# Adding the causal mask of a grouped-query attention stream on VectorE instead of on TensorE

### What is the reference?

```python
q = (hs @ wq.T).reshape(b, s, NH, HD).transpose(0, 2, 1, 3)
k = (hs @ wk.T).reshape(b, s, NKV, HD).transpose(0, 2, 1, 3)
...
q = _apply_rope(q, cos, sin)
k = _apply_rope(k, cos, sin)
scores = jnp.einsum('bhqd,bhkd->bhqk', q, k) / jnp.sqrt(jnp.float32(HD)).astype(hs.dtype)
causal = jnp.tril(jnp.ones((s, s), dtype=bool))
scores = jnp.where(causal[None, None], scores, jnp.finfo(scores.dtype).min)
probs = jax.nn.softmax(scores, axis=-1)
o = jnp.einsum('bhqk,bhkd->bhqd', probs, v)
o = o.transpose(0, 2, 1, 3).reshape(b, s, NH * HD)
return o @ wo.T
```

### What was edited?

For the units of the first stream the mask matmul is left out. The score matmul closes its accumulation group and announces the scores itself. VectorE then adds the bf16 mask to the diagonal block in PSUM, waits for its own addition with a new semaphore, and takes the maximum as before. The two later streams keep the matmul.

```diff
--- before.py
+++ after.py
@@ -181,7 +181,7 @@
         self.s_scores, self.s_max, self.s_exp = c.sem("scores"), c.sem("max"), c.sem("exp")
         self.s_fix, self.s_rcp, self.s_norm = c.sem("fix"), c.sem("rcp"), c.sem("norm")
         self.s_turned, self.s_pt_dve, self.s_pt_act = c.sem("turned"), c.sem("pt_dve"), c.sem("pt_act")
-        self.s_tick = c.sem("tick")
+        self.s_tick, self.s_mask = c.sem("tick"), c.sem("masked")
         self.s_pv, self.s_ot_hi, self.s_ot_lo = c.sem("pv"), c.sem("ot_hi"), c.sem("ot_lo")
 
     def step(self, u):
@@ -259,8 +259,12 @@
             if v >= len(self.SCORES):
 
                 pe.wait_ge(self.s_exp, v - len(self.SCORES) + 1)
-            pe.matmul(self.scores(v)[:, 0:n * P], q(h)[rows, i * P:(i + 1) * P], k(h)[rows, k0 * P:(k0 + n) * P],
-                      start=True, stop=False)
+            mm = pe.matmul(self.scores(v)[:, 0:n * P], q(h)[rows, i * P:(i + 1) * P], k(h)[rows, k0 * P:(k0 + n) * P],
+                      start=True, stop=u < self.first)
+            if u < self.first:
+                mm.then_inc(self.s_scores, 1)
+        if u < self.first:
+            return
         diag = i - k0
         for v in (u, u + 1):
             pe.matmul(self.scores(v)[:, diag * P:(diag + 1) * P], self.ident_b[:, :],
@@ -313,6 +317,11 @@
     def dve_max(self, dve, u):
         n = self.keys(u)[1]
         dve.wait_ge(self.s_scores, u + 1)
+        if u < self.first:
+            i, k0 = self.unit(u)[1], self.keys(u)[0]
+            diag = self.scores(u)[:, (i - k0) * P:(i - k0 + 1) * P]
+            dve.tensor_tensor(diag, diag, self.mask_lower[:, :], ALU.add).then_inc(self.s_mask, 1)
+            dve.wait_ge(self.s_mask, u + 1)
         dve.tensor_reduce(self.nmax[:, u % self.SMALL:u % self.SMALL + 1], self.scores(u)[:, 0:n * P], AX,
                           ALU.max, negate=True).then_inc(self.s_max, 1)
```

### Where does the old version spend its time?

How to read it: one execution, slowest core, us unless ns; L and a number is a source line. 1 busy time by engine, 2 the same in 40 slices (tenths; PEclk the granted TensorE clock), 3 DMA queues, 4 the chain that set the end, 5 groups by cost and what they waited for, 6 DMA issues and landing times. The chain is left out here.

```text
span 2699.5 us, 43538 instructions
## 1 busy us (share of the span) xinstructions
PE 2506.9 (93%) x14016; PEld 1591.7 (59%) x14016; DVE 1776.8 (66%) x4231; ACT 1222.2 (45%) x3459; POOL 837.9 (31%) x1250
## 2 busy tenths in 40 slices
PE   5589999999999999997999999999999987699997
PEld 3265656666666666664656556555555544588886
DVE  3457787878787877888477877868777785121222
ACT  1225444445444544445356656666665654111111
POOL 0044434434434444432133444443433332000000
PEclk8789999999999999997899999999999987799998
DMA  8622222222223222113232122221221102810111
GB/s 312 185 83 87 75 72 75 102 79 95 79 77 105 87 70 75 62 71 126 79 106 95 52 78 98 94 100 51 83 79 72 64 29 82 348 75 7 67 67 35
DMA packets 102930, 248.11 MB, mean 92 GB/s; under 512 B 19657, under 2 KB 23753, under 8 KB 97905
## 3 DMA queue, kind: packets, MB, share of 16 engines
q1 hardware_dynamic: 102624, 245.21, 25.4%
q10 hardware_dynamic: 80, 0.08, 0.0%
HBM read 164.98 MB, written 84.49 MB: 92 GB/s over the span
## 5 line engine op out<-in xcount | busy, mean ns | idle before, releaser
L376 POOL TENSOR_SCALAR att_w<-att_w,att_rs 128x128 f32<-128x128 f32 (+3 forms) x1024 | 683.9, 677 | 1276.6 <-DVE att_rs L329 1275.7
L363 ACT ACTIVATE att_w<-bank,att_nmax 128x128 f32<-128x128 f32 (+3 forms) x1024 | 540.7, 528 | 852.4 <-DVE att_nmax L316 846.0
L316 DVE TENSOR_REDUCE att_nmax<-bank 128x1 f32<-128x128 f32 (+3 forms) x1024 | 493.1, 482 | 400.2 <-PE bank L266 397.7
L278 PE MATMUL bank<-all_ident,att_w 128*128 128x128 f32 x2560 | 475.4, 287 | 13.9 <-ACT att_pt L346 8.7
L278 PEld LDWEIGHTS bank<-all_ident,att_w 128*128 128x128 f32 x2560 | 297.0, 144 | 243.9 <-issue 159.2
L711 DVE SCALAR_TENSOR_TENSOR att_lut_w<-att_eq,att_lut,att_lut_w 128x528 f32<-128x528 bf16 x480 | 416.4, 867 | 1.7
L346 ACT ACTIVATE att_pt<-bank 128x128 f32<-128x128 f32 (+3 forms) x768 | 319.6, 416 | 71.5 <-PE bank L278 70.9
L891 PE MATMUL bank<-mlp_h,mlp_w 128*128 128x512 f32 (+1 forms) x1056 | 248.1, 391 | 25.2 <-DMA mlp_w<-w_work 24.3
L262 PE MATMUL bank<-att_kt,att_qt 64*128 64x128 f32 (+3 forms) x1024 | 233.9, 491 | 11.1 <-ACT att_w L363 10.3
L262 PE MATMUL bank<-att_m_kt,att_m_qt 32*128 32x256 f32 (+3 forms) x1024 | 236.4, 492 | 6.2 <-ACT att_w L363 5.9
L891 PEld LDWEIGHTS bank<-mlp_h,mlp_w 128*128 128x128 f32 (+1 forms) x1056 | 196.7, 186 | 70.3 <-issue 26.0
(11 more groups left out here) (157 smaller groups left out, 3118.4 us busy)
## 6 DMA issues: line engine op xcount, KB each, us to landing
att_h<-h_work SPq DMA_DIRECT2D x16, 2048.0 KB, 8.0
att_x<-x_work SPq DMA_DIRECT2D x24, 1024.0 KB, 6.1
x_work<-att_x SPq DMA_DIRECT2D x24, 1024.0 KB, 4.6
h_work<-att_hh SPq DMA_DIRECT2D x48, 512.0 KB, 3.1
w_work<-att_lut_w SPq DMA_DIRECT2D x32, 528.0 KB, 3.1
mlp_w<-w_work SPq DMA_DIRECT2D x11, 1536.0 KB, 25.5
att_m_h<-h_work SPq DMA_DIRECT2D x8, 2048.0 KB, 8.0
mlp_h<-h_work SPq DMA_DIRECT2D x5, 2048.0 KB, 10.4
```

What stands on the lines that cost most here:

```text
L278: mm = pe.transpose(self.bank[self.TURNED[u % len(self.TURNED)]][:, to * P:(to + 1) * P], self.w[:, u % self.WR, m * P:(m + 1) * P], self. ...
L316: dve.tensor_reduce(self.nmax[:, u % self.SMALL:u % self.SMALL + 1], self.scores(u)[:, 0:n * P], AX, ALU.max, negate=True).then_inc(self.s ...
L363: act.activation(self.w[:, u % self.WR, 0:n * P], self.scores(u)[:, 0:n * P], ACT.Exp, bias=self.nmax[:, k:k + 1], accum_out=self.sums[:, ...
L376: pool.tensor_scalar(w, w, self.rs[:, k:k + 1], 1.0, ALU.mult, ALU.mult).then_inc(self.s_norm, 1)
```

### How fast was the old version?

| | |
|---|---|
| median of 3 runs | 2691.11 us (2689.93 to 2693.56) |
| profiled execution | 2701.42 us, span 2699.5 us |
| PE busy | 2506.9 us (93%) |
| PEld busy | 1591.7 us (59%) |
| VectorE busy | 1776.8 us (66%) |
| ScalarE busy | 1222.2 us (45%) |
| GpSimd busy | 837.9 us (31%) |
| mask matmuls of the lower mask (L266) | 768 (512 of the grouped-query stream, 256 of the next), of 229 ns at the median, first start 161.1 us, last 1796.7 us |

### What did the forecast say?

The prediction took TensorE to bound the grouped-query stream, with TensorE and VectorE both full after the change. 54 us gained and about 70 us lost made it net 16 us slower: 2707 us, range 2655 to 2775 us.

### Did it help?

Change in run time: +1.6%.

The changed kernel took 2733.29 us (median of 4 runs, 2731.13 to 2734.41), the kernel before 2690.52 us on the same chip: a ratio of 1.0156 with a 95% interval of 1.0138 to 1.0173, so 42.8 us slower. The forecast was 16 us slower. The profiled execution of the kernel before took 2701.4 us, more than its median, and that of the changed kernel 2731.1 us, so the two traces show only 29.7 us of the difference.

The account below looks back on a forecast made before the run.

Parts of the forecast that it names:

- TensorE bounds the stream: Grouped-query stream before the change: TensorE is the bound, busy 913.6 of 930 us, against 738.9 us for VectorE.
- A mask matmul costs TensorE 0.105 us, 54 us in all: Mask matmuls of the grouped-query stream: removing 512 at about 0.105 us each frees 54 us of TensorE's time.
- An addition costs VectorE 0.33 us: Mask addition in PSUM ahead of each maximum: 0.33 us of VectorE's time a unit, 144 us in the 930 us stretch.
- its two sums for the stretch: Busy times forecast for the 930 us stretch after the change: TensorE 868 us, VectorE 883 us, both full.
- The heavy stretches and the coupling lose about 70 us: Grouped-query stream: heavy VectorE stretches lose 2 us, coupling of two full engines a few per cent more; about 70 us lost.
- the leg from score to maximum to exponential: VectorE's part between score and exponential gets longer with the addition, though a pair's first score is now announced earlier.
- the three score banks: Only three score banks lie between TensorE and VectorE's heavy stretches, which grow to 6.6 and 6.9 us per 6 us.
- The rest of the program is unchanged: Everything outside the grouped-query stream: no change in time.

### Why the direction was right and the size was not

**The cause.** The change is slower because it lays 166 us of additions (512, one for each unit, that is for each query tile of a head, with 0.325 us from the start of one to the start of the maximum) on a VectorE that was already full in stretches: from 340 to 360 us of the kernel before it was busy 19.4 of 20 us. With the mask simply left out the kernel took 2668.0 us, 29.5 us less than the kernel before; the additions then cost 70 us, and the change ends 42.8 us slower. That this price is one of VectorE's load, and not of the addition as such, is shown by making room: with part of VectorE's table lookup cut away in the stream (about 150 us of it: from the second term on the lookup covers 66 of its 528 columns), the same additions cost 17 us instead of 70, and the change was 15.1 us faster than the unchanged kernel with the same cut (2633.5 against 2648.6 us).

**TensorE bounds the stream: half right.** It was busy 913.6 of 930 us, and the forecast took it for the bound. But cutting 150 us of VectorE's work alone, at 80% busy, made the unchanged kernel 48.9 us faster. Before the change a us of VectorE's work cost a third of a us; after it, two thirds: the same cut gave 105 us there, where each lookup term got shorter by 0.86 less 0.29 us and each compare by 0.45 less 0.34 us, 165 us in all. The averages hide that VectorE's work comes in bursts. The page "Perfetto Trace Analysis" of the Trainium skill, section "Identifying the Most-Contended Engine", has one find the engine with the highest occupancy and optimize it first, but says that the busy share of the matmuls is not a good measure for TensorE, and has one use that of the weight loads instead, together with the share of the peak rate. This trace agrees in part: weight loads were busy 569.7 of 930 us (61%) and VectorE 738.9 us (79%), and VectorE's work did have a price. But with the shortened lookup TensorE had no room left, busy 599.97 of 600 us, though its weight loads were busy for 377.8 us only.

**A mask matmul costs TensorE 0.105 us, 54 us in all: wrong, and this step made most of the error.** Of the 26.8 us between the forecast loss of 16 us and the measured 42.8, it is 24.5: with the masks left out and nothing put in their place the gain came out at 29.5 us. There are two reasons. First, the 0.105 us were read from a pair with the values' product behind it. The kernel before, from 640 us (start, duration):

```profile
640.45 0.28 PE L266 MATMUL bank<-all_mask_lower,all_ident_b 128*128 128x128 bf16 x2
640.58 0.28 PE L278 MATMUL bank<-all_ident,att_w 128*128 128x128 f32 x1
...
645.57 0.28 PE L266 MATMUL bank<-all_mask_lower,all_ident_b 128*128 128x128 bf16 x2
645.78 0.87 PE L301 MATMUL bank<-att_pt,att_v 128*64 128x384 f32 x4
...
650.43 0.28 PE L266 MATMUL bank<-all_mask_lower,all_ident_b 128*128 128x128 bf16 x2
650.64 0.44 PE L301 MATMUL bank<-att_pt,att_v 128*64 128x128 f32 x4
...
655.25 0.29 PE L266 MATMUL bank<-all_mask_lower,all_ident_b 128*128 128x128 bf16 x2
655.37 0.60 PE L278 MATMUL bank<-all_ident,att_w 128*128 128x128 f32 x4
```

With 1 or 4 key blocks the next matmul starts 0.21 us behind the start of the pair; with 2 or 3 blocks a transpose follows, and it starts 0.12 to 0.13 us behind. And of these 0.12 us a part comes back when the pair is gone, since the transposes then take longer. For 2 blocks, the kernel before and the changed kernel:

```profile
654.61 0.70 PE L262 MATMUL bank<-att_kt,att_qt 64*128 64x256 f32 x4
...
655.73 0.95 PE L1511 MATMUL bank<-att_wkv,att_h 128*128 128x256 f32 x6
```

```profile
645.10 0.70 PE L262 MATMUL bank<-att_kt,att_qt 64*128 64x256 f32 x4
645.73 0.66 PE L282 MATMUL bank<-all_ident,att_w 128*128 128x128 f32 x4
646.14 1.65 PE L1520 MATMUL bank<-att_wo,att_ot 128*128 128x512 f32 x6
```

From the first score to what follows the four transposes it takes 1.12 us with the pair and 1.04 us without. In two kernels with VectorE's lookup cut, where TensorE waits for next to nothing, the same distance, read for each number of blocks at the median, shrinks by 0.22, 0.07, 0.08 and 0.22 us for 1 to 4 blocks when the mask is left out: 0.145 us a pair at the mean, 0.073 us a matmul, 37 us in all. Whole units bear this out: they took 2.133 us with the mask matmuls and 2.059 us without, 0.074 us less, 38 us in all. Secondly, with VectorE as loaded as it was, TensorE can't run on by all it is given, as it meets late results sooner: of the 38 us the kernel kept 29.5.

**An addition costs VectorE 0.33 us: right.** Its duration is 290 ns, and the maximum starts 0.325 us after the addition in the mean of 512. The forecast put 435 units of 2.14 us into the stretch from 270 to 1200 us; the kernel before has 419 maxima there, so 2.22 us each. That moves its two sums for the stretch by a few us and not the 54 us, which go by 512 units. It expected TensorE busy for 868 us and VectorE for 883 us there; they were busy 877.6 and 826.3 us, as the slower kernel has fewer units in the stretch (408) and TensorE's busy time contains waits.

**The heavy stretches and the coupling lose about 70 us: right in size, partly by luck, and the place was only half seen.** The additions cost 70 us by the ratios, 72 by the medians. The forecast did not add its 70 us up: read as 2 us lost in every 24 us, its heavy stretches alone would have made 95 us over the 1143 us of the stream. And it looked at the leg from score to maximum to exponential and at the three score banks. Moving a somewhat longer addition behind the maximum, off that leg, did not help: that kernel took 2759.3 us against 2697.5 us of the kernel before, and per us of VectorE's time it cost the same 0.42. The idle time of TensorE in the changed kernel lies mostly elsewhere, in waits for VectorE's copies of the transposed weights ahead of the product with the values: 29.2 us in 29 waits between 270 and 1200 us, against 10.4 us in 26 waits before. Score banks did come somewhat later too: what the 64 groups of four-block score matmuls took beyond the shortest of them grew from 18.2 to 27.4 us in sum. Anything in VectorE's order behind the addition is late, not only the maximum.

**What busy time hid.** A share of 98% busy looked like 98% work. The same 384 units, from the first score of unit 64 to that of unit 448, show what it was; the columns are the stretch, its length and the busy times of TensorE, its weight loads, VectorE, ScalarE and GpSimd, each with its number of instructions, then the granted clock and the DMA. First the kernel before, then the same with the shortened lookup:

```profile
295.60:1144.70 849.10, 835.04 (x4899) 520.98 (x4898) 674.90 (x1581) 404.70 (x1230) 349.07 (x528) 1.00 0.23 83
283.70:1102.90 819.20, 819.17 (x4899) 515.33 (x4898) 565.73 (x1581) 409.37 (x1230) 330.30 (x528) 1.00 0.24 86
```

Then, with the same instructions on TensorE (but for one at an edge), the changed kernel, the one with the mask only left out, and this one with the shortened lookup:

```profile
296.30:1170.20 873.90, 825.31 (x4514) 505.44 (x4513) 777.71 (x1965) 402.88 (x1230) 337.44 (x528) 0.99 0.23 80
287.40:1113.10 825.70, 807.48 (x4513) 503.11 (x4512) 675.67 (x1581) 403.25 (x1230) 351.58 (x528) 1.00 0.24 85
276.60:1067.30 790.70, 790.61 (x4513) 497.59 (x4512) 565.32 (x1581) 407.58 (x1230) 330.33 (x528) 1.00 0.25 89
```

The two kernels with shortened lookup and without additions have next to no idle time, so 819.2 us and 790.7 us are taken as TensorE's work with and without the mask matmuls. The kernel before then waits for 29.9 us, 14.1 us of it idle and 15.8 us counted as busy. The changed kernel waits for 83.2 us, 48.6 us of it idle and 34.6 us counted as busy. Its work fell by 28.5 us and its waiting rose by 53.3 us, so the same units took 24.8 us more; the rest of the later start of the second stream arises at the two ends of the first. With the mask only left out the waiting was 35.0 us. One group in which busy time holds a wait, at 654 us of the changed kernel, beside one at 761 us without:

```profile
654.11 2.04 PE L262 MATMUL bank<-att_kt,att_qt 64*128 64x512 f32 x4
```

```profile
761.96 1.13 PE L262 MATMUL bank<-att_kt,att_qt 64*128 64x512 f32 x4
```

The same four score matmuls take 2.04 us in one place and 1.13 us in the other; in the code only the wait for a score bank stands between them.

**The rest of the program is unchanged: right.** From the first score of the second stream to the end it took 1355.8 us before and 1352.8 us after.

### What carries over to other kernels?

Ask of the second-busiest engine how its work is spread, not only how much there is: 80% busy on average, with stretches of 20 us at 97%, meant that each added us cost 0.42 us at once. Work moved from a full engine to a fairly full one pays only after room is made in the stretches that are full; here less lookup work turned 42.8 us lost into 15.1 us won. And read the cost of a small instruction with all its neighbours, and past them, since they can take longer once it is gone: the same pair of mask matmuls cost 0.22 us ahead of one neighbour and 0.07 us ahead of another.

### What did the runs show of the hardware?

The addition with one operand in PSUM took 277 to 300 ns every time. The one with both operands in SBUF (128x160) took 305 ns at best, 314 at the median and 1193 at worst, with a mean near 396. The page "SBUF — State Buffer" of the Trainium skill, section "SBUF: two separate sides", says that a VectorE instruction with two SBUF inputs and a GpSimd instruction that reads SBUF exclude each other on a shared pair of ports, and that the later one waits for the whole of the other. The trace agrees. Of the 512 additions with two SBUF inputs, 396 took at most 0.32 us and 116 took 0.43 us or more; each of these 116 began while a GpSimd instruction ran, and each ended 0.16 to 0.19 us behind the end of that instruction. One of them, started at 386.56 us beside an addition of GpSimd that ends at 387.46 us, ends at 387.64 us instead of 386.87:

```profile
386.16 1.30 POOL L1216 TENSOR_TENSOR att_qn<-att_qn,att_rn 128x512 f32<-128x512 f32 x1
...
386.56 1.08 DVE L324 TENSOR_TENSOR att_scratch<-all_ident,all_ident_b 128x160 bf16<-128x160 f32 x1
```

The longest ones stood behind the rotary addition of GpSimd (1.36 us at the mean for 128x512 in that run), others behind its normalization (0.83 us for 128x512). In the changed kernel 160 of the 512 additions with an operand in PSUM began while GpSimd ran, and none took more than 300 ns. No run took GpSimd's work away, so this rests on the times in these two traces.

That the same 128x128 mask matmul costs TensorE 0.11 us ahead of the values' product and under 0.04 us ahead of transposes was not expected either; why wasn't tried.
